# The forward pass of a time-warping alignment, split into two half rows on different lanes

**Profiler page.** One profiled execution on the slowest core, in us unless ns is written; L12 is line 12 of the kernel. 1 busy time (PEld: TensorE's weight loads), 2 busy tenths in 40 slices (PEclk: granted clock), 3 DMA queues, 4 the chain that ended last, 5 costly groups with the idle time before them and its releaser, 6 DMA issues. The chain is left out here.

```text
span 1230.8 us, 26782 instructions
## 1 busy us (share of the span) xinstructions
PE 914.5 (74%) x8047; PEld 709.4 (58%) x8047; DVE 858.6 (70%) x2273; ACT 713.7 (58%) x2761; POOL 345.4 (28%) x786
## 2 busy tenths in 40 slices
PE   3999999984910000299994999999999969888673
PEld 2788777873500000278884777877778734554362
DVE  4567777765799979765555567777777727999635
ACT  2677777764310000222222799999999928888643
POOL 2123333331000200050000034544445463666500
PEclk8899999997655555669997899999999987999997
DMA  6500000000422140020000000000000000000001
GB/s 161 129 2 1 0 0 0 1 1 23 53 34 43 19 68 0 6 64 2 0 0 0 1 2 2 0 0 0 0 0 2 2 1 1 1 0 1 1 1 34
DMA packets 29863, 20.26 MB, mean 16 GB/s; under 512 B 6960, under 2 KB 28352, under 8 KB 29552
## 3 DMA queue, kind: packets, MB, share of 16 engines
q1 hardware_dynamic: 27648, 17.22, 7.2%
q10 hardware_dynamic: 2144, 2.18, 0.7%
HBM read 15.18 MB, written 4.21 MB: 16 GB/s over the span
## 5 line engine op out<-in xcount | busy, mean ns | idle before, releaser
L411 ACT ACTIVATE plain_prob<-plain_psc,plain_negmax 128x128 f32<-128x128 f32 x512 | 185.6, 414 | 0.0
L411 ACT ACTIVATION_READ_ACCUMULATOR plain_prob<-plain_psc,plain_negmax 128x1 f32 x512 | 130.5, 256 | 0.0
L973 PE MATMUL dtw_hi_bank<-const_f_sb,dtw_enter 16*128 16x16 f32 x2 | 0.6, 365 | 153.5 <-PEq L918 153.5
L640 ACT ACT_TABLE_LOAD x3 | 3.8, 1283 | 176.1 <-PEq L970 164.7
L411 ACT ACTIVATE causal_prob<-causal_prob,causal_negmax 128x128 f32<-128x128 f32 x256 | 98.9, 393 | 0.8 <-DVE causal_negmax L460 0.8
L411 ACT ACTIVATE rope_prob<-rope_psc,rope_negmax 128x128 f32<-128x128 f32 x256 | 91.5, 388 | 4.9 <-DVE rope_negmax L460 4.2
L460 DVE TENSOR_REDUCE plain_negmax<-plain_psc 128x4 f32<-128x512 f32 x128 | 87.2, 682 | 10.2 <-PE plain_psc L268 10.2
L443 DVE TENSOR_TENSOR plain_prob<-plain_prob,plain_share 128x512 f32<-128x512 f32 x128 | 90.3, 705 | 4.4
L973 PEld LDWEIGHTS dtw_hi_bank<-const_f_sb,dtw_enter 16*128 16x128 f32 x2 | 0.5, 305 | 153.7 <-issue 153.7
L424 ACT ACTIVATE plain_probT<-plain_ppt 128x512 f32<-128x512 f32 x128 | 80.4, 628 | 8.3 <-PE plain_ppt L331 8.3
L331 PE MATMUL plain_ppt<-const_f_sb,plain_prob 128*128 128x128 f32 x512 | 77.1, 273 | 4.2 <-ACT plain_probT L424 4.2
(11 more groups left out here) (388 smaller groups left out, 2600.7 us busy)
## 6 DMA issues: line engine op xcount, KB each, us to landing
raw_L_attn_w_qkv<-in_L_attn_w_qkv_dram SPq DMA_DIRECT2D x3, 512.0 KB, 11.3
w_L_ffn_c_fc<-in_L_ffn_c_fc_dram SPq DMA_DIRECT2D x1, 1536.0 KB, 7.3
w_L_attn_w_qkv<-in_L_attn_w_qkv_dram SPq DMA_DIRECT2D x1, 1536.0 KB, 6.3
dist_dram<-dtw_a SPq DMA_DIRECT2D x4, 256.0 KB, 2.3
out_dram<-x_all SPq DMA_DIRECT2D x1, 1024.0 KB, 5.1
cost_dram<-dtw_cost SPq DMA_DIRECT2D x3, 258.0 KB, 3.8
dtw_here<-cost_dram SPq DMA_DIRECT2D x3, 258.0 KB
dtw_above<-cost_dram SPq DMA_DIRECT2D x3, 258.0 KB
```

The costliest lines, as they stand in the source:

```text
L411: ins = act.activation(prob[ge % 4][:, n * P:(n + 1) * P], (prob if kind == "causal" else psc)[ge % 4] [:, n * P:(n + 1) * P], ACT.Exp, bi ...
L640: act.preload_act_table(ACT.Abs_reciprocal_sqrt)
L973: pe.matmul(hi_bank[:, 0:NB], enter[:, :], consts["ident"][0:NB, 0:NB], start=True, stop=True).then_inc(hi_made, 1)
```

**Starting point.**

| | us |
|---|---|
| time, median of 3 runs (1234.17 to 1242.72) | 1238.85 |
| the profiled execution, own time | 1232.64 |
| its span | 1230.8 |
| first scan of the forward pass starts at | 312.67 |
| last scan of the forward pass starts at | 409.64 |
| VectorE busy from 313 to 410 | 87.89 of 97.00 |
| ScalarE busy from 313 to 410 | 13.59 of 97.00 |
| TensorE busy from 313 to 410, granted clock 0.57 | 28.47 of 97.00 |
| VectorE's part of the side work, 410.0 to 417.8 | 7.8 |
| first operation of the next block starts at | 418.07 |
| a 256 KB load of distances, issue to landing | 7.5 |

**Reference program.**

```python
def _dtw_cost(D):                       # D: 128 x 128 distances, one table for each of 16 sequences
    row0 = jnp.cumsum(D[0])
    def row_step(prev_row, d_row):
        first = d_row[0] + prev_row[0]
        def col_step(left, inp):
            d_ij, up, diag = inp
            r = d_ij + jnp.minimum(jnp.minimum(up, left), diag)
            return (r, r)
        _, rest = lax.scan(col_step, first, (d_row[1:], prev_row[1:], prev_row[:-1]))
        row = jnp.concatenate([first[None], rest])
        return (row, row)
    _, rows = lax.scan(row_step, row0, D[1:])
    return jnp.concatenate([row0[None], rows], axis=0)
```

**Patch.** Each row is computed in two halves of 64 columns. The left half stays on partitions 0 to 15, the right half lies on partitions 32 to 47 and six rows behind, so that one operation on 48 partitions computes the left half of row i and the right half of row i - 6. ScalarE copies the last value of each left half row to column 0 of a ring of `low` rows on the right half's lanes; there it enters as the first column of a scan of 65 columns. Partitions 16 to 31 hold a copy of the left half's distances. The side work of ScalarE becomes a generator, of which one piece is taken after every third edge.

```diff
+    HALF_P, W, LAG, RING = P // 2, P // 2 + 1, 6, 12
+    SLOTS = 1 + P + LAG
...
-            cost = sb("cost", [NB, R1 * R1], part)
-            low = [sb(f"low{i}", [NB, P], part) for i in range(2)]
-            rows = cost[:, :].rearrange("b (i j) -> b i j", j=R1)
+            cost = sb("cost", [48, SLOTS * W], part)
+            low = sb("low", [48, RING, W], part)
+            rows = cost[:, :].rearrange("b (i j) -> b i j", j=W)
...
                 @block.sync
                 def _(sp):
                     for n, (i0, i1) in enumerate(BLOCKS):
-                        sp.dma_start(rows[:, 1 + i0:1 + i1, 1:R1], dist_dram[:, i0:i1, :])\
+                        sp.dma_start(rows[0:NB, 1 + i0:1 + i1, 1:W], dist_dram[:, i0:i1, 0:HALF_P])\
                           .then_inc(d_loaded[n], 16)
-                    sp.wait_ge(edges, 3)
-                    sp.dma_start(cost_dram[:, 0, :], rows[:, 0, :]).then_inc(cost_stored, 16)
+                        sp.dma_start(rows[32:48, 1 + LAG + i0:1 + LAG + i1, 1:W], dist_dram[:, i0:i1, HALF_P:P])\
+                          .then_inc(d_loaded[n], 16)
+                    sp.wait_ge(edges, 6)
+                    sp.dma_start(cost_dram[:, 0, 0:W], rows[0:NB, 0, :]).then_inc(cost_stored, 16)
+                    sp.dma_start(cost_dram[:, 0, W:R1], rows[32:48, 0, 1:W]).then_inc(cost_stored, 16)
                     for n, (i0, i1) in enumerate(BLOCKS):
 
                         sp.wait_ge(row_ready, i1)
-                        sp.dma_start(cost_dram[:, 1 + i0:1 + i1, :], rows[:, 1 + i0:1 + i1, :])\
+                        sp.dma_start(cost_dram[:, 1 + i0:1 + i1, 0:W], rows[0:NB, 1 + i0:1 + i1, :])\
                           .then_inc(cost_stored, 16)
-                        sp.wait_ge(cost_stored, 16 * (n + 2))
+
+                        sp.wait_ge(row_ready, i1 + LAG)
+                        sp.dma_start(cost_dram[:, 1 + i0:1 + i1, W:R1],
+                                     rows[32:48, 1 + LAG + i0:1 + LAG + i1, 1:W]).then_inc(cost_stored, 16)
+                        sp.wait_ge(cost_stored, 32 * (n + 2))
...
                 @block.scalar
                 def _(act):
-                    side.scalar(act)
+                    for n, (i0, i1) in enumerate(BLOCKS):
+
+                        act.dma_start(rows[NB:2 * NB, 1 + i0:1 + i1, 1:W], dist_dram[:, i0:i1, 0:HALF_P])\
+                           .then_inc(d_loaded[n], 16)
+                    others = side.scalar(act)
+                    for i in range(P):
+
+                        act.wait_ge(row_ready, i + 1)
+                        act.activation(low[32:48, (i + LAG) % RING, 0:1], rows[0:NB, 1 + i, HALF_P:W], ACT.Copy)\
+                           .then_inc(handed, 1)
+                        if i % 3 == 2:
+                            next(others, None)
+                    for _ in others:
+                        pass
...
                 @block.vector
                 def _(dve):
                     dve.memset(rows[:, 0, :], BIG).then_inc(edges, 1)
-                    dve.memset(rows[:, 1:R1, 0:1], BIG).then_inc(edges, 1)
-                    dve.memset(low[0][:, :], BIG).then_inc(edges, 1)
-                    dve.wait_ge(edges, 3)
-
-
-                    for i in range(P):
+                    dve.memset(rows[:, 2:SLOTS, 0:1], 0.0).then_inc(edges, 1)
+                    dve.memset(rows[:, 1, 0:1], BIG).then_inc(edges, 1)
+                    dve.memset(low[:, :, :], BIG).then_inc(edges, 1)
+
+                    dve.memset(rows[32:48, 1:1 + LAG, 1:W], BIG).then_inc(edges, 1)
+                    dve.memset(rows[0:32, 1 + P:SLOTS, 1:W], 0.0).then_inc(edges, 1)
+                    dve.wait_ge(edges, 6)
+
+
+                    for i in range(P + LAG):
                         for n, (i0, _) in enumerate(BLOCKS):
                             if i == i0:
-                                dve.wait_ge(d_loaded[n], 16)
-                        if i > 0:
-                            dve.wait_ge(row_ready, i)
-                            dve.tensor_tensor(low[i % 2][:, :], cost[:, i * R1 + 1:(i + 1) * R1],
-                                              cost[:, i * R1:i * R1 + P], op=ALU.min)\
-                               .then_inc(low_ready, 1)
-                            dve.wait_ge(low_ready, i)
-                        here_row = cost[:, (i + 1) * R1 + 1:(i + 2) * R1]
-
-                        dve.tensor_tensor_scan(here_row, low[i % 2][:, :], here_row,
-                                               BIG if i else 0.0, ALU.min, ALU.add).then_inc(row_ready, 1)
+                                dve.wait_ge(d_loaded[n], 48)
+                        if i == 0:
+
+                            dve.tensor_tensor_scan(rows[:, 1, 1:W], low[:, 0, 1:W], rows[:, 1, 1:W], 0.0,
+                                                   ALU.min, ALU.add).then_inc(row_ready, 1)
+                            continue
+                        dve.wait_ge(row_ready, i)
+                        dve.tensor_tensor(low[:, i % RING, 1:W], rows[:, i, 1:W], rows[:, i, 0:HALF_P], op=ALU.min)\
+                           .then_inc(low_ready, 1)
+                        dve.wait_ge(low_ready, i)
+
+                        wait(dve, handed, i - LAG + 1)
+                        here_row = rows[:, i + 1, :]
+                        dve.tensor_tensor_scan(here_row, low[:, i % RING, :], here_row, BIG, ALU.min, ALU.add)\
+                           .then_inc(row_ready, 1)
                     side.vector(dve)
```

More of the change, by code:

```diff
@@ L775, in alignment_stage @@
         with ExitStack() as part:
-            cost = sb("cost", [NB, R1 * R1], part)
-            low = [sb(f"low{i}", [NB, P], part) for i in range(2)]
-            rows = cost[:, :].rearrange("b (i j) -> b i j", j=R1)
+            cost = sb("cost", [48, SLOTS * W], part)
+            low = sb("low", [48, RING, W], part)
+            rows = cost[:, :].rearrange("b (i j) -> b i j", j=W)
             d_loaded, edges = [sem(f"d_loaded{i}") for i in range(len(BLOCKS))], sem("edges")
             low_ready, row_ready, cost_stored = sem("low_ready"), sem("row_ready"), sem("cost_stored")
-            cost_loaded, col_ready = sem("cost_loaded"), sem("col_ready")
+            cost_loaded, col_ready, handed = sem("cost_loaded"), sem("col_ready"), sem("handed")
             side = later_work(part, sem)
@@ L1392, in scalar @@
                .then_inc(self.w_moved, 1)
+            yield
             if n == 1:
```

**Estimate beforehand.** VectorE's unresting row chain of one minimum and one scan was taken to bound the stage. Shorter operations less second waits, start and ScalarE's waits: 22.2 - 9.0 - 1 - 1.5 = 10.7 us less, 1228 us, range 1219 to 1236.

**Outcome.** Faster: a run takes 1.1% less time than it did.

The changed kernel takes 1221.63 us, the median of four runs (1214.27 to 1228.44), beside 1236.51 us for the kernel before on the same chip: a ratio of 0.989, with a 95% interval of 0.985 to 0.993. By the ratio it is 1.1 per cent, some 14 us, faster; the two medians lie 15 us apart. A second series gave 1218.93 us as the median of six runs and a ratio of 0.990 (0.985 to 0.995).

A forecast was written before the change was run, and what follows sets the result against it.

The forecast's parts named there:

- Shorter operations: VectorE's row chain: scan 0.281 us, minimum 0.210 us, a step 0.563 us; 134 steps take 75.4 us, 22.2 us less.
- The second wait at every scan: VectorE's scans from the sixth step on wait for a second semaphore: 0.07 us each, 128 times, gives back 9.0 us.
- Start of the pass: At the start of the stage, more and smaller loads and more clearing cost 1 us.
- ScalarE's waits for TensorE, which make its edges late: ScalarE's waits between its own copies may reach past the six rows of lag once or twice: 1.5 us lost.
- The feared way to a slower kernel: ScalarE's side-work waits for TensorE stop edges and VectorE for their whole length: about 1243 us; slower by over 1%: 0.05.

**Why the prediction was right, and where its sum was wrong.**

The forecast was a kernel 10.7 us faster, at 1228 us; it took 1221.63 us, some 14 to 15 us less than before, and its alignment stage became 17.1 us shorter (107.7 to 90.6 us in the traces). The forecast gave 0.53 to a change within 1 per cent and 0.42 to more; the ratio came out at 0.989, and its interval, 0.985 to 0.993, crosses that border. The direction and its cause were right. That the time fell near the forecast is in part luck: the sum held 9.0 us against the change that are not there, and without them it would have said 19.7 us less, 1219 us, which is the lower end of the range that was given.

**The main cause: the two operations of each row became shorter, and almost nothing was put between them.** VectorE's chain of one minimum and one scan per row (a step) sets the length of the stage. The scan went from 412 to 285 ns and the minimum from 279 to 218 ns, so an ordinary step takes 0.572 us and not 0.761, which outweighs the six steps more: the forward pass went from 97.4 to 79.2 us. The kernel before, with the right 64 columns of each row left out and no split, took 71.8 us for it. That puts 25.6 us on the narrower operations and 7.4 us on all that the split adds.

**Shorter operations: right.** The prediction took a cost per column from longer operations and said 0.281 us for the scan and 0.210 us for the minimum, 0.563 us a step with the gaps and 75.4 us for 134. It called the 512 column operation a minimum; it is an addition, and both long ones ran on 128 lanes. The cost per column held all the same: 279 and 213 ns with 64 columns on 16 lanes, 285 and 218 ns with 48 lanes and the scan's 65th column. The two operations are 0.503 us and not 0.491, so this term was 1.6 us too hopeful.

**The second wait at every scan, priced at 0.07 us and 9.0 us in all: this step failed.** It is the wait for ScalarE's edge, the last value of the left half row that ScalarE copies to the lanes of the right half. The 0.07 us is real, but the prediction carried it from the starts of blocks to the scans without asking which of the two waits stands first. Of two waits, one is the instruction's own and the other stands alone ahead of it; here the one written first in the source became the instruction's own. The one that stands alone cost nothing when it had long been met, and 0.07 us when it was the one that ended last. The likely reason, which no trace shows, is that a met wait is passed while the operation before still runs. At a block's start the program has the wait for the scan above alone and ahead; at the changed kernel's scans the wait for ScalarE's edge. Swapping two lines of the source showed it: with the same instructions and durations the idle time ahead of the scans rose from 6.2 to 13.7 us, a step from 0.57 to 0.64 us and the pass from 79.2 to 87.0 us. In the kernel before, a long met wait written ahead of the wait for the scan made each row 0.83 us and the pass 106.3 us, while a wait for ScalarE written behind the wait for the minimum left it at 97.5 us. Where ScalarE was late, and so its wait the last to end, the scan followed the start of ScalarE's copies after 0.23 to 0.24 us with that wait as its own, and after 0.30 us with it standing alone. So it goes by which wait ends last, and not by which engine is waited for.

The Trainium skill, page "Perfetto Trace Analysis", section "Identifying Dependency Chains", says that an instruction which waits on several engines may have instructions inserted ahead of it that carry the additional wait conditions. This case agrees: with one more wait on each of 122 rows the trace has 26904 instructions and not 26782. The order of the conditions was worth 0 or 0.07 us a row. The same page of the Trainium skill, section "DVE / Act Engine Instruction", has the sequencer push an instruction into a wait queue and go on to decode the next. It would fit the 0.07 us if an instruction behind a separate wait is pushed only when that wait is over; no run here shows the sequencer, so that stays an assumption.

**Start of the pass, 1 us for more clearing and more, smaller loads: right, but a guess.** The first scan began 3.37 us after the first clearing and not 2.34. In three other profiles of the split kernel it was 2.75 to 2.99, so the loss is 0.4 to 1.0 us.

**ScalarE's waits for TensorE, which make its edges late, 1.5 us: right in kind, and in size by luck.** The waits were in the trace of the kernel before, but the 1.5 was worked out from none of them. One wait of 2.54 us outlasted the lag of six rows and cost 1.47 us; in a second profile two did and cost 2.9 us. The feared way to a slower kernel, that these waits would stop VectorE for their whole length (about 15 us), did not come: the lag, some 3.4 us, hid all but one or two, and the handover alone, put into the kernel before, cost 0.1 us.

**What was not in the sum:** some 0.7 us more in the pass. One load of distances came 0.6 us late, and two steps were longer by 0.2 and 0.4 us for a reason that stays open; against these 1.2 us stands mainly that the first row has no minimum. The terms then close: 9.0 us too much for waits, less 1.6 and 0.7, is 6.7 us, and the stage gained 6.4 us more than was said.

That the kernel's time showed 14 to 15 us of the 17.1 is within its scatter, a range of 14 us over four runs.

**What to carry to other kernels.**

Where an instruction has two waits, look in the built program which of them is the instruction's own: it should be the one that ends last, and swapping the two lines in the source decides it (here the line written first became the instruction's own). A serial chain of short operations is worth splitting over idle lanes when the durations of longer rows show a real cost per column. A handover to another engine with a few steps of lag was nearly free here, 0.1 us by itself; what it does cost, 1.5 to 2.9 us, came from waits of that engine that were longer than the lag. Time a change to one stage by that stage in the trace, when the rest of the kernel scatters by more than the gain.

**What the runs showed of the hardware that was not expected.**

- A second wait ahead of a VectorE instruction cost 0 us or 0.07 us by its place alone: nothing where the wait that ended last was the instruction's own, 0.07 us where that one stood alone, for waits on VectorE (a step of 0.57 or 0.64 us) and on ScalarE (0.23 or 0.30 us from the start of its copies).
- 48 lanes cost nearly the same as 16: a minimum over 64 columns took 218 ns on 48 lanes and 213 ns on 16.
- The part of the kernel behind the stage took from 804 to 819 us in traces of kernels that are the same there, at granted clocks from 0.88 to 0.91. TensorE's busy time for the same 5688 matmuls was 619.9 us in the shortest and 636.4 us in the longest. No experiment looked for what sets the clock.
- Six loads of 128 KB in pieces of 256 bytes on SyncE's queue took 9.3 us to land, where loads of 256 KB in pieces of 512 bytes had taken 7.5; three more of the 128 KB on ScalarE's queue took 6.0. The Trainium skill, page "DMA: Bandwidth & Descriptors", section "Specifications", gives 512 B as the least transfer for the full rate. The six agree in direction and the three do not, and there are also 18 loads and not six, so this case does not settle it.
